# GNN layer on one core: the tail sums of the first 42 node tiles are not turned to node order when the count matrix was found complete

**Profile.** How to read it: one execution, slowest core, us unless ns; L and a number is a source line. 1 busy time by engine, 2 the same in 40 slices (tenths; PEclk the granted TensorE clock), 3 DMA queues, 4 the chain that set the end, 5 groups by cost and what they waited for, 6 DMA issues and landing times.

```text
span 5788.1 us, 108985 instructions
## 1 busy us (share of the span) xinstructions
PE 4311.1 (74%) x30672; PEld 3458.0 (60%) x30673; DVE 2784.7 (48%) x7966; ACT 917.8 (16%) x2118; POOL 2936.9 (51%) x3031
## 2 busy tenths in 40 slices
PE   4656777888888888999689995566666666666665
PEld 3441344555555578999589994455555555555554
DVE  7978777777777763222342223522222222222225
ACT  0011233444455540000110000100000000000002
POOL 0011234455500005777447775277777777777772
PEclk9959999999999977999579996666666666666665
DMA  1000111121211114554135542122222222222221
GB/s 35 0 26 17 32 48 56 61 73 63 74 59 69 69 41 135 180 181 147 17 125 181 175 164 45 36 46 46 47 46 47 46 46 47 46 47 46 46 47 32
DMA packets 157792, 397.38 MB, mean 69 GB/s; under 512 B 67468, under 2 KB 80844, under 8 KB 139028
## 3 DMA queue, kind: packets, MB, share of 16 engines
q1 hardware_dynamic: 61204, 295.68, 14.5%
q0 software_dynamic: 96256, 98.76, 8.9%
HBM read 301.11 MB, written 93.12 MB: 68 GB/s over the span
## 4 chain that ended last, share of the span: by engine, by line
PE 34%; POOL 28%; issue 20%; DVE 11%; DVEq 5%; DMA 1%; SPq 0%; ACT 0%; POOLq 0%; ACTq 0%
POOL rows_flat L511 28%; PE ps L1281 13%; PE ps L1261 6%; PE ps L1382 5%; PE ps L1395 5%; PE ps L1253 5%; DVE sumT L986 4%; DVE hot L699 2%; DVE stage_fn L695 1%; PE ps L1239 1%; DVEq L1061 1%; DVEq L695 1%; DVE hot L1219 1%; DVEq L986 1%; DVE hot L689 0%
## 5 line engine op out<-in xcount | busy, mean ns | idle before, releaser
L511 POOL DMA_INDIRECT rows_flat<-table,row_stage x3008 | 2892.0, 961 | 1709.8 <-issue 1597.0
L1261 PE MATMUL ps<-hot,msg_flat 128*64 128x160 f32 x3136 | 815.2, 448 | 713.6 <-DVE msg_flat L807 713.6
L1261 PEld LDWEIGHTS ps<-hot,msg_flat 128*64 128x64 f32 x3136 | 655.8, 217 | 828.1 <-issue 722.5
L1382 PE MATMUL ps<-sumT,stage_fn 128*128 128x392 f16 x3848 | 835.3, 337 | 324.9 <-DVE sumT L986 190.2
L986 DVE TENSOR_SCALAR sumT<-stage_fn,sub_start,sumT 128x784 f16<-128x784 f16 x1924 | 865.2, 483 | 4.5 <-issue 3.5
L689 DVE TENSOR_SCALAR hot<-iota,dst_rel 128x160 f32<-128x160 f32 x3008 | 703.6, 304 | 226.4 <-issue 185.9
L1382 PEld LDWEIGHTS ps<-sumT,stage_fn 128*128 128x128 f16 x3848 | 300.7, 98 | 839.6 <-issue 543.9
L1281 PE MATMUL ps<-wide,ring 128*128 128x192 bf16 x9408 | 792.9, 246 | 0.0
L591 ACT ACTIVATE ring<-ps 128x784 fp8e4<-128x784 f32 x768 | 630.9, 822 | 983.3 <-PE ps L1382 956.0
L1281 PEld LDWEIGHTS ps<-wide,ring 128*128 128x128 fp8e4 x9408 | 771.2, 98 | 21.6 <-issue 21.6
L807 DVE TENSOR_TENSOR msg_flat<-rows_flat,ps 128x512 f32<-128x512 f32 x196 | 134.7, 687 | 1008.1 <-DMA rows_flat<-table,row_stage 990.8
(11 more groups left out here) (146 smaller groups left out, 2128.1 us busy)
## 6 DMA issues: line engine op xcount, KB each, us to landing
ring<-counts SPq DMA_DIRECT2D x96, 1568.0 KB
counts<-ring SPq DMA_DIRECT2D x48, 1568.0 KB, 6.3
rows_flat<-table,row_stage POOLq DMA_INDIRECT x3008
ring<-in_radial SPq DMA_DIRECT2D x196, 200.0 KB
table<-node SPq DMA_DIRECT2D x56, 224.0 KB, 1.9
out<-node SPq DMA_DIRECT2D x13, 224.0 KB
ring<-in_dst SPq DMA_DIRECT2D x1, 784.0 KB
ring<-in_src SPq DMA_DIRECT2D x1, 784.0 KB
```

Of the source, the lines that this page charges most:

```text
L511: nc.gpsimd.indirect_dma_start(out=rows[:, j, k * D:(k + 1) * D], out_offset=None, in_=table[:, :], in_offset=bass.IndirectOffsetOnAxis(ap ...
L1261: s = nc.tensor.matmul(to, of, mats[:, k, :], start=(k == 0), stop=(k == BLOCK_TILES - 1))
L1382: m = nc.tensor.matmul(to[:, c, :], sources[:, :, k], joint[k][:, c * (JOINT // 2):(c + 1) * (JOINT // 2)], start=first, stop=True, skip_g ...
```

**Old kernel.**

| what | before |
|---|---|
| median of 3 runs | 5772.55 us |
| the profiled execution: time, span | 5789.89 us, 5788.1 us |
| TensorE matmul busy | 4311.1 us (74%) |
| GpSimd busy | 2936.9 us (51%) |
| VectorE busy | 2784.7 us (48%) |
| ScalarE busy | 917.8 us (16%) |
| mean granted TensorE clock | 0.806 |
| chain that ended last | PE 34%, POOL 28%, issue 20%, DVE 11%, DVEq 5% |
| collection matmuls (588 on `both_halves`) | 126.5 us |
| collection copies of ScalarE (with those before the last product, 56) | 52.2 us |

**Reference program.**

```python
N, E, D = 12500, 200000, 64
def _gcn_conv(x, W, b, src, dst, norm):
    h = x @ W
    msg = h[src] * norm[:, None]
    out = jax.ops.segment_sum(msg, dst, num_segments=N)
    return out + b
...
norm = dinv[src] * dinv[dst]
x = jax.nn.relu(_gcn_conv(node_embed, W1, b1, src, dst, norm))
x = jax.nn.relu(_gcn_conv(x, W2, b2, src, dst, norm))
return _gcn_conv(x, W3, b3, src, dst, norm)
...
hv = x @ W_pre.T + b_pre
filt = edge_basis @ W_rad.T + b_rad
msg = hv[src] * filt
h = jax.ops.segment_sum(msg, dst, num_segments=N_NODES)
return jax.nn.silu(h @ W_post.T + b_post)
...
h = jnp.maximum(_layernorm(x, axis=-1), 0.0)
x = x + _L0_gnn_ref(h, ...)          # three graph convolutions
h = jnp.maximum(_layernorm(x, axis=-1), 0.0)
x = x + _L1_gnn_ref(h, ...)          # one pass with edge filters
```

**Patch.**

`HEAD_ONLY` is 48 // 14 = 3: three pairs of groups, 42 tiles, lie wholly in the head. Where `mode[4]` is over 0, ScalarE and TensorE don't work on those six groups and add 6 to the semaphores that they would have raised; DVE leaves out the addition of the product there, adds 6 to `z_used` ahead of its loop, and scales and adds the bias as before. Otherwise all 14 groups go as before. The test is made on each of the three engines in each of the three layers.

```diff
+HEAD_ONLY = HEAD // (2 * GROUP)
...
                 if p < GCN_LAYERS:
-                    with act.Fori(0, GROUPS // 2) as g2:
-                        for h in range(2):
-                            stage_sums(COLLECT(p), g2, h, P)
+                    def collect(first, end):
+                        with act.Fori(first, end) as g2:
+                            for h in range(2):
+                                stage_sums(COLLECT(p), g2, h, P)
+
+                    dense_pairs = act.value_load(mode[0:1, 4:5], min_val=0, max_val=PAIRS)
+                    with act.If(dense_pairs > 0):
+                        act.sem_inc(fn_staged, 2 * HEAD_ONLY)
+                    with act.Else():
+                        collect(0, HEAD_ONLY)
+                    collect(HEAD_ONLY, GROUPS // 2)
...
+                def collect(first, end, with_tail):
+                    with dve.Fori(first, end) as g2:
+                        for h in range(2):
+                            g = g2 * 2 + h
+                            mine = node[:, groups(g), :]
...
+                            if with_tail:
+                                z = z_of(COLLECT(p), g2, h)
+                                nc.vector.tensor_tensor(mine, mine, z, ALU.add).then_inc(z_used, 1)
+                                dve.wait_ge(z_used, g2 * 2 + (COLLECT(p) * GROUPS + h + 3))
+                            nc.vector.tensor_tensor(mine, mine, over_features(dinv[:, groups(g)]),
+                                                    ALU.mult).then_inc(step, 1)
+                            after(1)
+                            b = over_windows(bias[:, p, :], GROUP)
+                            if p < GCN_LAYERS - 1:
+                                nc.vector.tensor_tensor(mine, mine, b, ALU.add).then_inc(h_ready, 1)
+                            else:
+                                nc.vector.tensor_tensor(mine, mine, b, ALU.add).then_inc(step, 1)
+                                after(2)
+                                nc.vector.tensor_tensor(xs[:, groups(g), :], xs[:, groups(g), :], mine,
+                                                        ALU.add).then_inc(step, 1)
+
+                dense_pairs = dve.value_load(mode[0:1, 4:5], min_val=0, max_val=PAIRS)
+                with dve.If(dense_pairs > 0):
+                    dve.sem_inc(z_used, 2 * HEAD_ONLY)
+                    collect(0, HEAD_ONLY, False)
+                with dve.Else():
+                    collect(0, HEAD_ONLY, True)
+                collect(HEAD_ONLY, GROUPS // 2, True)
...
-                    with pe.Fori(0, GROUPS // 2) as g2:
-                        for h in range(2):
-                            product_z(COLLECT(p), g2, h, both_halves[:, :])
+                    def collect(first, end):
+                        with pe.Fori(first, end) as g2:
+                            for h in range(2):
+                                product_z(COLLECT(p), g2, h, both_halves[:, :])
+
+                    dense_pairs = pe.value_load(mode[0:1, 4:5], min_val=0, max_val=PAIRS)
+                    with pe.If(dense_pairs > 0):
+                        pe.sem_inc(z_ready, 2 * HEAD_ONLY)
+                    with pe.Else():
+                        collect(0, HEAD_ONLY)
+                    collect(HEAD_ONLY, GROUPS // 2)
```

More of the change, by code:

```diff
@@ L1173, in _ @@
                 n_steps = 1 if p < GCN_LAYERS - 1 else 3
-                with dve.Fori(0, GROUPS // 2) as g2:
-                    for h in range(2):
[L1176 to L1193, removed]
@@ new lines, in collect, with after @@
+                def collect(first, end, with_tail):
[3 more added lines that the diff above has]
+                            mine = node[:, groups(g), :]
+                            def after(k):
+                                dve.wait_ge(step, g2 * (2 * n_steps) + (at + h * n_steps + k))
+                            if with_tail:
[13 more added lines that the diff above has]
+                                                        ALU.add).then_inc(step, 1)
```

**Forecast.** TensorE's matmuls were taken to set the pace where the change acts, with DVE waiting for x in the third layer. Gains of 13.5 + 13.5 + 4 = 31 us took 5772.5 to 5741.5 us, range 5734 to 5752.

**Outcome.** The kernel needs nearly the same time, 0.45% less.

| what | before | after |
|---|---|---|
| median of 20 runs each | 5785.34 us (5770.74 to 5816.99) | 5765.27 us (5723.57 to 5778.01) |
| mean of the same 20 runs | 5787.3 us | 5761.3 us |
| ratio, 95% interval | | 0.9955 [0.9937, 0.9973], some 26 us less (16 to 36) |
| span of the profiled execution | 5788.1 us | 5737.6 us |
| TensorE matmul busy | 4311.1 us | 4237.7 us |

The change makes the kernel faster by 0.45%. The three runs of before that were known first (5772.36 to 5772.57 us) lay near the low end of what the same kernel does: 17 more put its median at 5785 us. Both kernels scatter by about 50 us, which is more than the change is worth, so two executions alone can't be set against each other. The two traces differ by 50.5 us, twice the ratio.

The account below looks back on a forecast made before the run.

Parts of the forecast that it names:

- TensorE sets the pace in the first two layers: First two layers' collections: TensorE's 42.08 us of matmuls set the time; 27 us replace 42, about 13.5 us less each after loads and jumps.
- the third layer gains 4 us: Third layer's collection: after DVE's wait for x, about 34 us replace 40; with the new loads, 4 us are gained.
- 5772.5 - 31 = 5741.5 us: Whole kernel: gains of 13.5 + 13.5 + 4 = 31 us, all on the chain, come off 5772.5 us.
- The way to slower: Projection before the last pass: losing its clock costs 29 us; with exposed jumps, about 5787 us; chance of slower 0.02.
- the edge passes only shift: Edge passes: they only shift, while the 31 us gained in the collections all lie on the chain.

**Why the prediction came out wrong, step by step.**

The prediction was 5741.5 us (5734 to 5752), 31 us under 5772.5 us. Measured were 5765.3 us in the median of 20 runs, with a ratio of 0.9955 [0.9937, 0.9973] to before, which is 16 to 36 us less. Of the 23.8 us between 5765.3 and 5741.5 us, 12.8 us come from the time that was taken for the kernel before, and 11.0 us from a difference of the medians of 20.1 us in place of 31 us.

**The main cause of the measured gain is TensorE's shorter collection.** The collection, the stage behind each edge pass in which the tail sums are turned to node order, held 42.08 us of unbroken matmuls for 14 groups; with six groups left out, 26.2 us stand there (8.1 us in which VectorE does the six, then 18.15 us of matmuls). The whole stage takes 29.7 us in place of 45.6 us in each of the first two layers and 51.9 in place of 57.5 us in the third, 37.4 us in all. With the edit on VectorE alone the first two stayed at 45.6 and 45.5 us. With the edit on TensorE and ScalarE alone they fell to 36.1 and 36.0 us; VectorE's edit on top (six additions less, and the PSUM halves released at once for the next two groups) gave the remaining 6.3 to 6.4 us each. With the tests and jumps kept and nothing skipped they took 46.2 us.

**Step "TensorE sets the pace in the first two layers": right in mechanism.** The forecast was 13.5 us for each, and 15.9 us came. Two terms were too large. A group without tail costs VectorE 1.20 us, not 1.4 us, since the scaling of the next group begins before the bias addition of the last has quite ended (2108.30 against 2107.75 + 0.62 us); so 26.2 us stand for the 27 us of the forecast. And the new register loads and jumps cost 0.6 us where nothing was skipped, not 1.5 us; in the changed kernel they cost next to nothing, as 1.21 us of them stand where 1.26 us of waiting for ScalarE's first copy stood. The 2.73 us of issue that was taken as the price of a jump belongs to the jump over the whole pass that sums all edges again, and stands in both kernels.

**Step "the third layer gains 4 us": right in mechanism.** VectorE waits for x there, then does its six groups, and only then do TensorE's last six count. Measured were 5.6 us in one pair of traces and 4.9 us in the other (57.2 to 52.3). VectorE took 1.95 us for a group with three operations, not 2.05 us: 11.8 us from its first scaling to the first addition of a product (3546.08 to 3557.89), not 12.3 us. The forecast took 2 us off for the new loads; from the arrival of x to VectorE's first operation 1.2 us passed, against 0.4 us before, so they cost 0.8 us.

**Step "5772.5 - 31 = 5741.5 us": this failed.** The first number was taken as the kernel's time, as three runs agreed within 0.2 us. It lies near the low end of a wide spread: in 20 runs the same kernel has a median of 5785.3 us and reaches 5817 us. From that median the same 31 us would have led to 5754 us, still 11 us under the measured median. The second number was meant as a sum of terms that all show in the total. The three collections gave 37.4 us, more than the 31 us forecast, yet the means of the two sets of 20 runs differ by 26.0 us (5787.3 - 5761.3); where the rest went is open (below). The range of 18 us was narrower than the scatter of either kernel.

**Where the scatter comes from.** Each projection, the stage that multiplies the node features with a layer's weights, is a run of about 290 fp32 matmuls, and TensorE's clock in it is not the same in all executions. In two traces of the unchanged kernel before, the projection of the second layer took 66.0 and 53.9 us, that of the third 66.1 and 54.9 us, and that before the last pass 38.7 and 67.8 us, at mean clocks of 0.50 and 0.65, 0.50 and 0.66, 0.94 and 0.50. The changed kernel had 53.9 and 66.1 us, 54.0 and 54.2 us, and 38.4 us twice. That is 12 + 12 + 29 = 53 us that can come or go by execution in one program, beside a spread of 46 us in 20 runs of before and 54 us in 20 of the changed kernel. The first layer's projection took 68.4 to 68.5 us in seven traces and 57.7 us in one, that of the kernel with VectorE's edit alone. Outside collections and projections the eight traces still differ by up to 11.5 us (5400.1 to 5411.6 us). The other runs were not traced, so how much of their scatter is the clock's is not shown.

**The way to slower.** The prediction named the loss of the last projection's high clock, at 29 us, as something the change might bring. The size was right (29.1 us between two traces), but it happens without the change: once in two traces of before, and not in the two of the changed kernel. It also came in the kernel with TensorE's and ScalarE's edit alone (67.9 us).

**What stays open.** The mean gain is 26.0 us in one comparison and 32.7 us in another (5791.2 over 31 runs of before, 5758.4 over 10 of the changed kernel), with ratios of 0.9955 [0.9937, 0.9973] and 0.9958 [0.9938, 0.9979]. The 37.4 us of the collections would be a ratio of 0.9935, just outside both. With the third layer left as before the ratio was 0.9943 [0.9923, 0.9962], where the 31.8 us of two collections ask for 0.9945. One candidate is that shorter collections cost the projections behind them some of their high clock. The eight traces don't point that way: the two middle projections had a stretch of it in five of six cases behind a collection of 29.7 us, in one of two behind one of 36 us, and in five of eight behind one of 45.6 to 46.2 us. Another is a small cost of the added code elsewhere. The prediction held that the edge passes only shift; that of the second layer stayed (626.3 to 626.2 us), that of the third took 627.8 us in both traces of the changed kernel against 624.6 and 626.4 us. All that is neither collection nor projection took 5405.8 to 5411.6 us in the five traces of kernels with the new tests on TensorE and ScalarE, and 5400.1 to 5406.3 us in the three without, 6 us more in the mean. That too may be chance; the runs don't tell these apart.

**The clock in a collection.** In the first layer's collection the clock stayed at 0.50 with TensorE busy for 41.5 of 42 us in before's first trace, and the projection behind it ran on for 66 us at 0.50. The Trainium skill, "TensorE: Matmul & The Clock Gate", Part 1 ("What's actually happening"), says that "the default state is throttled, and activity releases the throttle". By that rule the clock would rise early in each collection; here it did not, and the measurement decides. The same page, "Seeing it yourself", notes that on trn2 the clock has been seen stuck, at a quarter, for 50 us and more; here it was a half and never less, for the collection and the projection together (45.6 + 66.0 us).

**What to carry to other kernels.**

Take the worth of a change from the length of its own stage in the trace, and find out how far a kernel's time scatters by more than three runs before that worth is set against a total: here three runs within 0.2 us of each other lay 13 us under the median of 20. When work is left out in a pipeline of two buffers, look at both sides: here the producer's share alone gave 9.5 of the 15.9 us, and the last 6.4 us came only when the consumer released the buffers for the next groups at once and had less to do for each group. Of two engines that take turns, cutting the work of the one that waits buys nothing (45.6 us with VectorE's part alone), but once the other is shorter, it is that engine's work that stands in the chain.

**What the runs showed of the hardware.**

- TensorE's granted clock in a projection of fp32 matmuls differs between executions of one program: 66.0 us at a mean of 0.50 or 53.9 us at 0.65, and 38.7 us at 0.94 or 67.8 us at 0.50. The high level (2.4 GHz) may be missing in a stretch where TensorE is busy without a break: in none of the collections of the first two layers, in eight traces, did it come while the 24 to 42 us of matmuls ran.
- In the two projections behind these collections it came in 11 of 16 cases, once each, 1.6 to 3.8 us after the collection's last matmul and for 13.7 or 17.1 us. In the other five, TensorE had done the same work before and it did not come.
- After 47.3 us without a matmul (the layer norm, with VectorE's last addition ahead of it) the clock was high in most of the projection in six of eight traces (38.4 to 38.7 us) and stayed at the low level in two (67.8 and 67.9 us). What decides that is not shown.
- The new register load and test on each of three engines cost 0.6 us in a collection; the jump over a whole pass shows 2.7 to 3.1 us of issue in the eight traces.
